# Order of the tile visits in two fused deformable convolution layers

**Trace summary.** One profiled execution on the slowest core, in us unless ns is written; L12 is line 12 of the kernel. 1 busy time (PEld: TensorE's weight loads), 2 busy tenths in 40 slices (PEclk: granted clock), 3 DMA queues, 4 the chain that ended last, 5 costly groups with the idle time before them and its releaser, 6 DMA issues. The chain is left out here.

```text
span 555.8 us, 17960 instructions
## 1 busy us (share of the span) xinstructions
PE 499.6 (90%) x7888; PEld 373.0 (67%) x7888; DVE 347.5 (63%) x544; ACT 348.7 (63%) x642; POOL 34.3 (6%) x51
## 2 busy tenths in 40 slices
PE   3889999899999999999999999989898989988870
PEld 1379999899987775666666756667666666665650
DVE  5830002310029667766767677667879989999877
ACT  1233333333347888787877887876858869788643
POOL 0000000000000000000000000000010220312523
PEclk9999999999999999999999999999999999999975
DMA  8999986476000000000000000000000211102223
GB/s 341 415 420 390 349 310 264 152 274 256 1 2 3 4 4 1 2 4 2 2 2 3 4 1 4 2 3 2 2 3 4 77 40 40 61 20 77 78 75 151
DMA packets 12267, 53.45 MB, mean 96 GB/s; under 512 B 1176, under 2 KB 1432, under 8 KB 8096
## 3 DMA queue, kind: packets, MB, share of 16 engines
q1 hardware_dynamic: 12048, 52.19, 24.5%
q10 hardware_dynamic: 144, 0.13, 0.1%
HBM read 43.93 MB, written 8.39 MB: 94 GB/s over the span
## 5 line engine op out<-in xcount | busy, mean ns | idle before, releaser
L934 PEld LDWEIGHTS psum<-s_src,g_sb 128*64 128x64 f32 x2560 | 79.8, 138 | 31.8 <-issue 23.4
L1209 DVE TENSOR_TENSOR st<-arena 128x576 f32<-128x576 f32 x128 | 90.8, 751 | 0.8
L934 PE MATMUL psum<-s_src,g_sb 128*64 128x64 f32 x2560 | 88.7, 224 | 0.0
L911 PE MATMUL psum<-c2w,out 64*64 64x320 f32 x1024 | 85.1, 442 | 0.8 <-DVE arena L1290 0.8
L512 ACT ACTIVATE g_sb<-psum 128x640 f32<-128x640 f32 x128 | 83.3, 709 | 1.0 <-PE psum L911 0.9
L426 ACT ACTIVATE s_src<-psum,cst 128x128 f32<-128x128 f32 x128 | 36.5, 370 | 68.6 <-PE psum L772 68.5
L504 ACT ACTIVATE s_src<-psum 128x1152 f32<-128x1152 f32 x64 | 72.0, 1125 | 11.7 <-PE psum L890 11.7
L885 PEld LDWEIGHTS psum<-cst,st 128*128 128x128 f32 x512 | 55.0, 141 | 29.3 <-issue 23.1
L885 PE MATMUL psum<-cst,st 128*128 128x128 f32 x512 | 70.3, 280 | 3.4 <-issue 2.2
L772 PE MATMUL psum<-st,arena 128*128 128x128 f32 x512 | 60.5, 276 | 0.2 <-issue 0.2
L772 PEld LDWEIGHTS psum<-st,arena 128*128 128x128 f32 x512 | 59.4, 192 | 1.4 <-issue 0.5
(11 more groups left out here) (150 smaller groups left out, 624.2 us busy)
## 6 DMA issues: line engine op xcount, KB each, us to landing
arena<-in_w SPq DMA_DIRECT2D x32, 1024.0 KB, 7.9
x<-in_x SPq DMA_DIRECT2D x16, 512.0 KB, 9.9
out_y<-x SPq DMA_DIRECT2D x15, 512.0 KB, 3.1
c2w<-in_c2w SPq DMA_DIRECT2D x1, 640.0 KB
cst<-in_consts SPq DMA_DIRECT2D x1, 546.5 KB, 16.0
out_y<-x SPq DMA_DIRECT2D x2, 256.0 KB, 2.6
offw<-in_offw SPq DMA_DIRECT2D x2, 144.0 KB
c3w<-in_c3w SPq DMA_DIRECT2D x2, 128.0 KB
```

The costliest lines, as they stand in the source:

```text
L911: ins = mm(bank[(3, 6)[i] + h][tap * CB:(tap + 1) * CB, 0:GW], out1[r, c:c + PIX], c2w[r, l, tap, :], start=True, stop=True)
L934: ins = mm(bank[5][h * CB:(h + 1) * CB, c:c + PIX], g_sb[:, n % 2, i, h, j * CB:(j + 1) * CB], s_src[:, n % 2, chunk, i * PIX:(i + 1) * PI ...
L1209: dv.tensor_tensor(st[:, 2 * (n % 2) + h, :].rearrange("p (k a b) -> p k a b", k=TAPS, a=IMG_H), spread(hats[:, w % 4, h, q, 1], 3, full), ...
```

**Old kernel.**

| | before |
|---|---|
| median of 3 runs | 557.8 us (555.88 to 557.87) |
| profiled execution: its own time | 557.97 us |
| profiled execution: span | 555.8 us |
| TensorE (PE) busy | 499.6 us, 90% |
| VectorE (DVE) busy | 347.5 us, 63% |
| ScalarE (ACT) busy | 348.7 us, 63% |
| GpSimd (POOL) busy | 34.3 us, 6% |
| mean granted TensorE clock | 0.982 |

**Computes.**

```python
def _L3_conv_ref(x, ...):                    # the second deformable layer
    out = conv(x, w1)                        # 256 -> 64 channels
    out = relu(group_norm(out, gn1_scale, gn1_bias))
    om = conv(out, w_off, pad=1) + b_off[None, :, None, None]
    off_x, off_y, mask = om[:, :9], om[:, 9:18], sigmoid(om[:, 18:])
    sampled = bilinear_sample(out, grid_y + off_y, grid_x + off_x) * mask
    out = einsum('bckhw,ock->bohw', sampled, w2)
    out = relu(group_norm(out, gn2_scale, gn2_bias))
    out = conv(out, w3)                      # 64 -> 256 channels
    out = group_norm(out, gn3_scale, gn3_bias)
    return relu(out + x)
# _L2_conv_ref is the same with bn(...), constants per channel, for each group_norm
x = L0(x); x = L1(x); x = L2(x); x = L3(x)
```

**Change tried.** The order of the 16 visits. Before, all eight tiles of the first layer come first, then all eight of the second. After, five tiles of the first layer come, then second-layer tile 0, first-layer 5, second-layer 1, first-layer 6, second-layer 2, first-layer 7, and then second-layer tiles 3 to 7. Every list of the engines is made from this order; the rest of the code is as before.

```diff
-VISITS = [(l, t) for l in range(2) for t in range(TILES)]
+AHEAD = TILES - 3
+VISITS = [(0, t) for t in range(AHEAD)]
+for i in range(TILES - AHEAD):
+    VISITS += [(1, i), (0, AHEAD + i)]
+VISITS += [(1, t) for t in range(TILES - AHEAD, TILES)]
```

**After the run.** Run time stayed within half a per cent, up by 0.31%.

| | before | after |
|---|---|---|
| median | 556.61 us (555.62 to 559.29, 17 runs) | 558.73 us (556.77 to 561.08, 17 runs) |
| profiled execution: its own time | 557.97 us | 558.04 us |
| span | 555.8 us | 555.9 us |
| VectorE busy | 347.5 us | 348.2 us |
| TensorE busy | 499.6 us | 495.8 us |

The ratio after to before is 1.0031, 95% interval 1.0016 to 1.0046: slower by about 1.7 us. The ratio is that of all 17 runs of each, not of the two medians. The forecast was 553.5 us.

A forecast was written before the change was run, and what follows sets the result against it. The prediction took TensorE and VectorE to limit the kernel by turns, with TensorE bounding an interleaved pair. From 557.8 us it took 3.3 for three pairs and 1.0 for the ring, giving 553.5 us, range 547.5 to 560.0.

The forecast's parts named there:

- VectorE limits the old second-layer visits: Visits with three second-layer tiles behind them: VectorE busy 21.45 of 24.04 and 21.29 of 22.29 us, TensorE losing 3.3 and 1.8.
- A pair of visits takes 45.2 us before: One visit of each layer in the old order: 22.03 plus the mean of 24.04 and 22.29 us.
- A pair in turns takes 44.1 us: One visit of each layer, interleaved: TensorE's 41.9 us plus 2.2 of remaining wait, 1.1 less per pair, 3.3 for three.
- The ring between VectorE's scaling and GpSimd gives 1 us: Old tail of visits: two VectorE scalings wait in a loop with five small GpSimd operations; turns open it, 1 us allowed.
- The strongest way to the other side: Mixed visits with about 22.5 us of VectorE work: three pairs at 47 us, 563 us; slower by over 0.5% given 0.17.

The follow-up runs named there:

- the first experiments: Residual additions cut, or one x addition moved a step later, each in old and new order: ratios 0.9995, 0.9981, 0.9989 and 1.0011 beside the old order's 556.68 us.

**Why the prediction was wrong.**

**The outcome and its cause.** Visiting the two layers in turns made the kernel slower by 0.31% (0.16 to 0.46%), about 1.7 us, where 4.3 us less was forecast. The main cause is VectorE coming late to the centring of the third group norm (it subtracts the group means as it reads the third convolution's result out of its banks). TensorE's products write the banks that this centring empties, and in the new order they waited 3.3 us for it over the visits, against 0.8 before. It is late because a mixed visit, a first-layer one between second-layer ones, puts the residual additions and scaling of a tile three visits back, the group-norm work of two other tiles and the x addition into one VectorE list, ahead of it. With one x addition of 1.22 us moved behind the centring, and nothing left out, the new order took 555.8 us beside 556.7 of the old one (ratio 0.9989, 0.9971 to 1.0008), and the two light visits (second-layer ones between first-layer ones) went from 22.00 and 21.49 us to 20.84 each. The same move in the old order gave 1.0011 (0.9992 to 1.0029), so no gain. Added up from the traces with the pauses of TensorE left out, the eight visits from the first mixed one on take 179.6 us before and 180.9 after, an estimate: the late centring costs 1.8 us and the order saves 0.5. That is 1.3 of the 1.7 us measured; the rest is open and within the interval. The granted clock does not account for it: the new order's runs average 557.7 us at a mean clock of 0.987 to 0.988 (6 runs) and 559.6 at 0.984 or less (10), the old order's, taken at another time, 555.7 (15 runs) and 557.6 at 0.983 or less (16), so 2 us apart at either.

**"VectorE limits the old second-layer visits": wrong.** VectorE was busy 21.3 of 22.3 us there, and I read that as a limit that spreading would lift. With the residual additions cut to an eighth VectorE had 19.5 us to do, and the visits still took 22.29 and 22.28 us; the kernel's ratio was 0.9995 (0.9981 to 1.0010). TensorE, busy 20.5 us of them by the profile, bounds these visits together with short waits of 0.5 to 0.6 us for ScalarE's copies and for a variance sum. A nearly full engine that nobody waits for is no limit. The list of TensorE's waits could have been read beforehand: its largest entry that ends in VectorE's work, 4.2 us for variance sums, stayed at 4.2 us with the additions cut, and only the 0.8 us for a centring in the last visit went.

**"A pair of visits takes 45.2 us before": mis-sized by 0.9 us.** I averaged the old second-layer visits of 24.04 and 22.29 us. The 24.04 holds one pause of TensorE of 1.69 us, not waiting for any engine. It isn't VectorE's: with VectorE's work cut the same visit still had a pause of 1.75. It lasted 25.00 us there because the granted clock stood at half for over 3 us of it. A clean pair is 22.04 + 22.30 = 44.3 us. The kernel before:

```profile
450.06 1.03 PE L885 MATMUL psum<-cst,st 128*128 128x128 f32 x8 [1.69 <-issue]
```

**"A pair in turns takes 44.1 us": right for the first, wrong for the others.** The first pair took 23.68 + 20.60 = 44.28 us, as computed, which is no gain over 44.3. The second took 23.70 + 22.00 = 45.70, the late centring included; the third 24.18 + 21.49 = 45.67, with 0.5 us of the 24.18 in its step with the offset convolution (6.57 us against 6.08 in the second pair), where no centring is late. The sum treated a pair as one pool of VectorE work, 37.2 us beside TensorE's 41.9. The engines' lists are in order, and what counts is when within the pair one particular operation comes. A mean of 37.2 us says nothing of that.

**"The ring between VectorE's scaling and GpSimd gives 1 us": wrong.** The forecast took it that VectorE's scaling and GpSimd's scales hold each other up in the old visits and would not in turns. In the old order VectorE never sat idle in front of a scaling, since it had other work ahead of it. In turns it did, 1.51 us in each of the three light visits, so the ring appeared where it was to vanish. TensorE waited for it in neither order, and with the x addition moved the 4.5 us were still there and the kernel as fast as the old order.

**The strongest way to the other side** named the right engine, with the wrong size in the wrong visits: mixed visits with about 22.5 us of VectorE work were to run at 24 to 25 us and their neighbours at 22.0, 563 us in all. The mixed visits had 17.3 to 19.5 us of it and took 23.7 to 24.2; the neighbours took 20.6 to 22.0, and the loss showed there, not in the full visits.

The Trainium skill, Perfetto Trace Analysis, section Optimization Strategy, says that where the most contended engine changes over time, interleaving the regimes may improve performance. This case's trace disagrees in effect: the regimes differ by VectorE's busy time, 16 against 21 us a visit, but TensorE bounds both, although VectorE is the busier engine in the second (21.3 against 20.5 us), and the interleaved pair is no shorter (44.28 against 44.3 us). The same section says to look at the gaps on the engine and at what ends them. By that rule, the trace agrees: the list of what ended TensorE's waits named the centring.

**What to carry to other kernels.**

Before interleaving two stages to balance an engine, look for the waits that the engine in question ends on the bounding one: relieving an engine that was busy 96% of a visit with nobody waiting for it gained nothing there, and the added density can make one operation late that others need. After a reordering, look in each in-order list for what frees a buffer and put it ahead of work that nobody waits for. Do not take a stage's length from one sample that holds an unexplained pause.

**What the runs showed of the hardware.**

In every trace of the study TensorE stands still once for 1.1 to 1.9 us at about 446 to 452 us, with nothing that it waits for, at the end of the 144 matmuls of an offset convolution, whatever the order of the visits: 1.69 us before, and in the kernel after

```profile
450.93 1.03 PE L889 MATMUL psum<-cst,st 128*128 128x128 f32 x8 [1.88 <-issue]
```

Smaller excesses of 0.2 to 0.8 us fall in visits 2, 5, 7 and 10, counted from 0, with the long pause in visit 12, so every two to three visits, and not every trace has all of them. A visit has about 430 matmuls and as many weight loads. The Trainium skill, Runtime: NRT & Kernel Launch, section Instruction fetch mechanics, says that an engine's instructions are fetched in 16 KiB blocks, that TensorE's buffer holds 2048 of them, and that the cost of a block boundary is mostly hidden. The traces bear out the packets: the instruction queue moved one of 0.02 MB between 445 and 453 us in the kernel after. But it moved 17 of them between 400 and 520 us, most where TensorE did not stop. That fetching is what stops TensorE was not tried, and remains open.

The granted clock changed in places that differ from execution to execution. In the trace with the additions cut in the old order TensorE paused 1.75 us, ran on for 2 us at the full clock and then had half of it (1.2 GHz) for over 3 us, busy throughout:

```profile
452.30:455.50 3.20, 3.20 (x46) 1.96 (x40) 0.35 (x2) 3.17 (x7) 1.59 (x6) 0.50 0.02 5
```

Sixteen products took 2.16 us there against 1.31 in the kernel before, and the visit 25.00 us against 24.04. The old order with the x addition moved shows the same fall behind the same pause; the other traces have the pause and no fall, so the pause alone doesn't bring it. In the closing chain five of the eight traces, the one before among them, have half the clock for 3.4 or 6.8 us between 530 and 540 us, and took 34.5 to 35.9 us from the last group of sampling matmuls to the end. The other three, the one after among them, kept the full clock there and took 33.6 each. In all eight it falls to half near 540 to 547 us, behind TensorE's last matmuls. Over the 35 runs of the old order taken beside the first experiments, those with a mean clock of 0.987 or 0.988 average 555.7 us and those at 0.983 or less 557.6, so runs at different clocks differ by as much as the change made.
